# Per-half accumulation of four hidden products beside the up steps, and the first token half normalised first

### What is the reference?

```python
x = x + layernorm(ssm(layernorm(x)))        # u = x B^T; h_t = A h_(t-1) + u_t; y = h W^T + b
x = x + layernorm(ffn(layernorm(x)))
def ffn(x):                                 # weights ternary, s* a scale per output column
    h = silu(tlin(x, w1, s1)) * tlin(x, w2, s2)      # 256 -> 1024 (the up steps)
    h = gelu(tlin(h, h1, s1h))                       # 1024 -> 1024 (the third matrix)
    h = gelu(tlin(h, h2, s2h))                       # 1024 -> 1024
    return tlin(h, w3, s3)                           # 1024 -> 256
```

### What does the change do?

Four things. VectorE takes statistics and normalisation of t0's first half before the second half's statistics. Up steps of t0 turn through three PSUM banks instead of four, so that the fourth can hold a head mix; the second turn of half 1 goes to another bank. The head mixes are accumulated for one token half at a time: group q uses up step q's output and stands behind up step q + 3, for all 16 steps, with 256 columns instead of 512 per matmul. ScalarE's casts of the third matrix's first half move from up steps 11 to 15 to up steps 3 to 8. VectorE's other work keeps its places: weight checks behind up steps 11 and 12, t1's statistics behind 13, t1's normalisation behind 14. The counts of the warm-up products change.

```diff
-        side = [attn[0], attn[1], down[0], down[1]]
+        side = [attn[0], attn[1], down[1], ffn[3]]
...
-            return ffn[(i + 2) % 4][:, 0:HL], ffn[(i + 2) % 4][:, HL:L]
+            return ffn[(i + 2) % UP_BANKS][:, 0:HL], ffn[(i + 2) % UP_BANKS][:, HL:L]
+
+        def turn2_bank(t, h):
+            return down[0] if h and t.par == 0 else attn[h]
...
-        UP_CASTS = {11: (6,), 12: (7,), 13: (8,), 14: (9,), 15: (10, 11)}
+        UP_CASTS = {3: (6,), 4: (7,), 5: (8,), 6: (9,), 7: (10,), 8: (11,)}
...
-        WARM = (26, 8, 10, 8, 16)
+        WARM = (26, 18, 10, 4, 16)
...
-                        if i >= 4:
-                            pe.wait_ge(h0_done, up_no(t, i - 4))
-                        elif i >= 2:
-                            pe.wait_ge(mid_ready, block_no(t, i - 2))
+                        if i >= UP_BANKS:
+                            pe.wait_ge(h0_done, up_no(t, i - UP_BANKS))
+                        elif i >= 1:
+                            pe.wait_ge(mid_ready, block_no(t, i - 1))
...
-                def head_mixes(t, k):
-                    pe.wait_ge(h0_split, h0_no(t, k))
+                def head_mixes(t, q):
+                    h, k = divmod(q, KH)
+                    cols = half_cols(h)
+                    pe.wait_ge(h0_split, up_no(t, q))
                     if not exact:
                         pe.wait_ge(w_cast, CASTS_UP + k + 1)
                     for n in range(HEAD_MIXES):
-                        mm = mix_product(t, n, k)
-                        if k == KH - 1:
+                        mm = product(mix_bank(t, n)[:, cols], H1 + k * HID + n * P, h_op[0], k, cols,
+                                     q == 0, q == UP_STEPS[0] - 1)
+                        if q == UP_STEPS[0] - 1:
                             mm.then_inc(mix_done, 1)
...
                     up(t0, i)
-                    if i >= KH + LAG:
-                        head_mixes(t0, i - KH - LAG)
-                for k in range(KH - LAG, KH):
-                    head_mixes(t0, k)
+                    if i >= LAG:
+                        head_mixes(t0, i - LAG)
+                for q in range(UP_STEPS[0] - LAG, UP_STEPS[0]):
+                    head_mixes(t0, q)
...
-                for j in range(J):
-                    ln1_stats(t0, j)
-                for j in range(J):
-                    ln1(t0, j)
+                for h in range(2):
+                    for j in blocks_of(h):
+                        ln1_stats(t0, j)
+                    for j in blocks_of(h):
+                        ln1(t0, j)
```

More of the change, by code:

```diff
@@ L57, in ssm_ffn_kernel @@
     HEAD_MIXES = 4
+    UP_BANKS = 3
     UNIT_BUFS = 4
@@ L395, in product, with turn @@
                     return pe.matmul(bank, w, lo(op)[:, k, cols], start=False, stop=stop)
-                def turn(t, h, done, ready):
+                def turn(bank, t, h, done, ready):
                     for n, j in enumerate(blocks_of(h)):
@@ L401, in turn @@
                         for k in range(KD):
-                            mm = pe.transpose(attn[h][:, k * HL + n * P:k * HL + (n + 1) * P],
+                            mm = pe.transpose(bank[:, k * HL + n * P:k * HL + (n + 1) * P],
                                               normed[:, j, k * P:(k + 1) * P], ident[:, :])
@@ L461, in mix @@
                         pe.wait_ge(h0_done, up_no(t, KH - 2 + n // 2))
-                    elif n >= (4 if t.par else 8):
+                    elif n >= (4 if t.par else 7):
                         pe.wait_ge(gelu_done, mix_no(t, n - 4))
@@ L517, in one_pass @@
                 keep_warm(down[1], WARM[1])
-                turn(t0, 0, turn1_done, ln1_out)
+                turn(attn[0], t0, 0, turn1_done, ln1_out)
                 keep_warm(down[1], WARM[2])
@@ L526, in one_pass @@
                 readout(t0, 0, (0,))
-                turn(t0, 1, turn1_done, ln1_out)
+                turn(attn[1], t0, 1, turn1_done, ln1_out)
                 readout(t0, 0, (1,))
@@ L534, in one_pass @@
                 keep_warm(ffn[3], WARM[4])
-                turn(t0, 0, turn2_done, ln2_out)
+                turn(turn2_bank(t0, 0), t0, 0, turn2_done, ln2_out)
                 for j in blocks_of(1):
@@ L543, in one_pass @@
                     if i == SECOND_HALF:
-                        turn(t0, 1, turn2_done, ln2_out)
+                        turn(turn2_bank(t0, 1), t0, 1, turn2_done, ln2_out)
                     up(t0, i)
-                    if i >= KH + LAG:
-                        head_mixes(t0, i - KH - LAG)
-                for k in range(KH - LAG, KH):
-                    head_mixes(t0, k)
+                    if i >= LAG:
+                        head_mixes(t0, i - LAG)
+                for q in range(UP_STEPS[0] - LAG, UP_STEPS[0]):
+                    head_mixes(t0, q)
                 for n in range(HEAD_MIXES, MIXES):
@@ L557, in one_pass @@
                             pe.wait_ge(gelu_done, mix_no(t0, HEAD_MIXES - 1))
-                            turn(t1, h, turn1_done, ln1_out)
+                            turn(attn[h], t1, h, turn1_done, ln1_out)
                         if n == DRIVE:
@@ L565, in one_pass @@
                         if n == TURN2:
-                            turn(t1, h, turn2_done, ln2_out)
+                            turn(turn2_bank(t1, h), t1, h, turn2_done, ln2_out)
                 if not exact:
@@ L618, in turn2_hi @@
                     act.wait_ge(turn2_done, half_no(t, h))
-                    act.activation(hi(x_op)[:, :, half_cols(h)], attn[h][:, :].rearrange("p (k n) -> p k n", k=KD),
+                    act.activation(hi(x_op)[:, :, half_cols(h)], turn2_bank(t, h)[:, :].rearrange("p (k n) -> p k n", k=KD),
                                    ACT.Copy, scale=2.0 ** A_X).then_inc(x_hi, 1)
@@ L796, in x_lo @@
                     split(x_op, (slice(None), slice(None), half_cols(h)),
-                          attn[h][:, :].rearrange("p (k n) -> p k n", k=KD), A_X, x_split)
+                          turn2_bank(t, h)[:, :].rearrange("p (k n) -> p k n", k=KD), A_X, x_split)
                 def h0(t, i):
```

### What does the profiler show before the change?

One profiled execution on the slowest core, in us unless ns is written; L12 is line 12 of the kernel. 1 busy time (PEld: TensorE's weight loads), 2 busy tenths in 40 slices (PEclk: granted clock), 3 DMA queues, 4 the chain that ended last, 5 costly groups with the idle time before them and its releaser, 6 DMA issues.

```text
span 191.9 us, 2723 instructions; the slowest of 8 cores (190.8 to 191.9 us)
## 1 busy us (share of the span) xinstructions
PE 181.1 (94%) x1004; PEld 103.9 (54%) x1004; DVE 128.7 (67%) x326; ACT 77.8 (41%) x126; POOL 26.8 (14%) x75
## 2 busy tenths in 40 slices
PE   7799979999999999999999999999999999999940
PEld 7576858555457564454445556644444444444830
DVE  2549699996499496965996544658889642242790
ACT  3126769765996222131738445621121121322200
POOL 1506350023000043600000000011110000000140
PEclk9889999999999999999999999999999999999996
DMA  6999999994000000000000000000000000000011
GB/s 114 318 314 192 331 331 368 319 331 186 0 3 0 0 0 0 5 0 0 0 0 3 0 0 0 0 3 27 27 27 27 2 3 0 0 0 0 3 62 60
DMA packets 3908, 14.67 MB, mean 76 GB/s; under 512 B 561, under 2 KB 1585, under 8 KB 2482
## 3 DMA queue, kind: packets, MB, share of 16 engines
q1 hardware_dynamic: 3888, 14.44, 24.1%
q10 hardware_dynamic: 2, 0.00, 0.0%
HBM read 13.39 MB, written 1.05 MB: 75 GB/s over the span
## 4 chain that ended last, share of the span: by engine, by line
PE 87%; DVE 6%; DMA 2%; POOL 1%; issue 1%; POOLq 0%; SPq 0%; DVEq 0%
PE ffn L394 31%; PE ffn L395 31%; DMA x_io<-x_dram 2%; PE attn L410 2%; PE attn L402 2%; DVE stats L721 2%; PE down L410 2%; PE attn L394 2%; PE down L422 2%; PE down L395 2%; PE attn L395 2%; PE down L394 2%; PE down L496 2%; PE down L495 2%; PE ffn L422 1%
## 5 line engine op out<-in xcount | busy, mean ns | idle before, releaser
L394 PE MATMUL ffn<-h_op,w_f 128*128 128x512 f16 x224 | 84.9, 379 | 0.0
L395 PE MATMUL ffn<-h_op,w_f 128*128 128x512 f16 x224 | 84.9, 379 | 0.0
L654 ACT ACTIVATE full<-ffn,mix_scale 128x512 f32<-128x512 f32 x28 | 19.2, 687 | 70.7 <-PE ffn L395 70.7
L831 DVE TENSOR_SCALAR h_op<-full 128x512 f16<-128x512 f32 x32 | 13.6, 424 | 35.5 <-ACT full L654 35.2
L395 PEld LDWEIGHTS ffn<-h_op,w_f 128*128 128x128 f16 x224 | 21.9, 98 | 26.1
L394 PEld LDWEIGHTS ffn<-h_op,w_f 128*128 128x128 f16 x224 | 21.9, 98 | 25.9
L738 DVE SCALAR_TENSOR_TENSOR h_op<-full,h_op 128x512 f16<-128x512 f32 (+1 forms) x56 | 34.2, 610 | 1.3
L345 POOL TENSOR_TENSOR var_plus<-mean_var,eps 128x1 f32<-128x1 f32 x28 | 6.0, 216 | 152.4 <-DVE mean_var L723 152.1
L395 PE MATMUL ffn<-x_op,w_f 128*128 128x256 f16 (+1 forms) x96 | 26.4, 308 | 0.0
L394 PE MATMUL ffn<-x_op,w_f 128*128 128x256 f16 (+1 forms) x96 | 26.4, 308 | 0.0
L803 DVE SCALAR_TENSOR_TENSOR full<-ffn,gate_scale,full 128x256 f32<-128x256 f32 (+1 forms) x24 | 13.5, 564 | 8.9 <-ACT full L630 8.8
(11 more groups left out here) (94 smaller groups left out, 201.0 us busy)
## 6 DMA issues: line engine op xcount, KB each, us to landing
w_f<-w_dram SPq DMA_DIRECT2D x5, 1024.0 KB, 28.9
h_op<-w_dram SPq DMA_DIRECT2D x4, 1024.0 KB, 12.4
w_spare<-w_dram SPq DMA_DIRECT2D x2, 1024.0 KB, 21.8
x_io<-x_dram SPq DMA_DIRECT2D x4, 256.0 KB, 13.9
out_dram<-x_io SPq DMA_DIRECT2D x8, 128.0 KB, 1.7
bw_sb<-bw_dram SPq DMA_DIRECT2D x2, 256.0 KB, 5.7
rows_sb<-rows_dram SPq DMA_DIRECT2D x1, 256.0 KB, 15.6
cols_sb<-cols_dram SPq DMA_DIRECT2D x1, 17.0 KB, 5.5
```

What stands on the lines that cost most here:

```text
L394: pe.matmul(bank, w, hi(op)[:, k, cols], start=start, stop=False)
L395: return pe.matmul(bank, w, lo(op)[:, k, cols], start=False, stop=stop)
L654: act.activation(full[n % UNIT_BUFS][:, :], mix_bank(t, n)[:, :], ACT.Gelu, scale=mix_scale[:, layer, c:c + 1]).then_inc(gelu_done, 1)
L831: dve.tensor_scalar(hi(op)[part], full[n % UNIT_BUFS][:, :], 2.0 ** power, None, ALU.mult).then_inc(g_hi, 1)
```

### How long did it take before?

| | |
|---|---|
| device time, median of 3 runs | 194.59 us (193.93 to 220.5) |
| the profiled execution: time, span of its slowest core | 193.65 us, 191.9 us |
| TensorE (PE) busy | 181.1 us, 94% |
| VectorE (DVE) busy | 128.7 us, 67% |
| ScalarE (ACT) busy | 77.8 us, 41% |
| TensorE's share of the chain that ended last | 87% |
| TensorE's waits for the normalised blocks (turns) | 2.5 us in 3 waits; after the last of them, at 27.3 us, none |
| granted clock, 8 to 11 us / the rest of the first 33 us | 0.51 / 0.92 to 1.00 |

### Did it help?

New time over old: 1.0317, so slower.

The changed kernel takes 200.56 us (median of 4 runs, 199.94 to 200.7) against 194.26 us before: a ratio of 1.0317, 95% interval 1.0285 to 1.0348. It is slower by 6.3 us. One run of the kernel before took 220.5 us in a slower state of the chip; without it that kernel's median is 193.93 us, and the ratio is of fast runs alone.

The account below looks back on a forecast made before the run. TensorE, 94% busy and never waiting from 27.3 us, was taken as the bound. The stage ends 3.6 us later (nearer 2.7 with a spared clock drop, 5 with a new one); forecast 198.2 us, range 196.1 to 200.6.

Parts of the forecast that it names:

- VectorE's list behind up step 11: Gate product to last split: stays 12.75 us, including two 2.28 us weight checks and the other tile's statistics.
- the last split: End of VectorE's work for the stage: forecast near 53.5 us, with the stage ending near 54.7 us.
- new waits for the splits of the first two up steps: Second turn: products fill the 1.1 us wait but wait about as long for VectorE's splits of steps 0 and 1.
- 11.4 us of TensorE work: TensorE work left beside VectorE's list after up step 11, forecast at about 11.4 us instead of 17.5.
- three groups follow the last up step: Kernel before: three products of 1.73 us came last, the seventh starting at 47.61 us and the stage ending near 51.07.
- The order costs, not the shapes: Products: twice as many half-width matmuls cost the same, 0.109 us per 256 columns; what moves is the order.
- The start: Chain to first up step: first pair normalised at about 6.15 instead of 6.82 us, 0.7 us off.
- the spared lower clock: Stretch from 8 to 11 us, granted clock 0.51: more warm-up products may spare it, up to 1 us.
- The clock: Case of a new clock drop in the 2 us stalls: loss nearer 5 us.
- 3.6 us for the stage: Stage ends near 54.7 us, 3.6 us later; everything behind it is TensorE's and shifts by as much.

### Why was the prediction right, and which of its steps missed?

**The main cause.** The changed kernel loses its time because VectorE's list at the end of the up steps no longer fits beside TensorE's work. Behind up step 11 TensorE used to have four up steps and eight groups of head-mix products of 1.73 us, 17.3 us in all; the same count of groups is now half as wide, 0.87 us each, and leaves 10.5 us, since the rest has moved ahead of that step. VectorE still has 12.8 us to do from there on: two weight checks of 2.28 us, the other tile's four statistics and four normalisations, and the last splits among and behind them. On the slowest core TensorE waits 0.34, 1.80 and 1.58 us for splits, and its clock falls to the lower level in the last of these waits. The stretch from the first up step to the fifth output block, where the four head mixes are done, took 35.8 to 36.0 us instead of 30.1. With the checks and the other tile's work moved to up steps 5 to 12, and nothing else altered, the kernel took 193.8 us, a ratio of 0.9998 (0.9975 to 1.0021) to the kernel before. All of the loss is in where those instructions stand.

**Direction and mechanism: right.** The forecast said that VectorE's list behind up step 11 stays 12.75 us long, begins later and sets the end of the stage. It measured 12.77 us, and it began 20.3 us behind the first up step instead of 13.3, the 7.0 us of eight groups of 0.87. The forecast put the last split at 53.5 us; it ended at 54.67 us. That error of 1.2 us is the error of the start, below: the first up step was 0.6 us late instead of 0.7 early. Also right was that new waits for the splits of the first two up steps would be about as long as the 1.1 us wait that they replace: 0.63 and 0.73 us against 1.13. One figure beside it was loose: the forecast put 11.4 us of TensorE work beside VectorE's list, where four up steps and eight groups of 0.873 us make 10.5. The end of the stage was worked out from VectorE's list, and that figure did not enter it. Nor do three groups follow the last up step in the kernel before, as was written, but four (and four in the changed one).

**The order costs, not the shapes: right.** The forecast took twice as many matmuls of half the width for the same price, 0.109 us per 256 columns. The stretch from the first up step to the fifth output block is 30.1 to 30.2 us with the narrow matmuls once VectorE's list is out of the way, as with the wide ones before. The Trainium skill ("TensorE: Matmul & The Clock Gate", section "Back-to-back issue gap") gives N / 2.4 + 2.5 ns at the higher clock as the isolated gap of one matmul, which makes an estimate of 109 ns for 256 columns and 216 for 512. The traces agree with that, at 0.109 and 0.216 us. For a stream of pairs of a weight load and a matmul, as this kernel issues, the same section of the Trainium skill gives about 131 ns at 512 columns; here the traces differ, at 0.216 us.

**The start: missed.** The forecast took 0.7 us off the chain to the first up step, and up to 1 us more for the spared lower clock. The step that failed took the order of arrivals on one core for that of every core, and left out what the longer row of warm-up products costs. On the slowest core before, the second half of x came 2.0 us behind the first, so VectorE normalised the first pair 3.08 us after it began its statistics. On six of the eight cores before, VectorE found the second half there when it had done the first, and it took only 2.4 us; after the change it is 2.41 us on all. For those six there was nothing to gain. And on five of the eight cores of the changed kernel the longer row of 18 warm-up products, at half pace (2.10 us on the slowest core, 1.18 on another), held up the turn, the transposes of the normalised blocks: it started at 7.8 us, 0.5 to 1.2 us after the first pair had been normalised. Nor was the lower pace spared on the slowest core: the four drive products behind the turn took 2.02 us, as they had taken 2.04. On the slowest core the first up step came at 21.58 us, 0.64 us later than before instead of 0.7 or more earlier. In time it is a wash: with the old start put back the changed kernel took 200.91 us instead of 200.56, within what the runs resolve.

**The clock: named as a case, not in the likeliest sum.** The forecast gave 198.2 us with the clock steady, and said that a new fall in the 2 us waits would bring the loss near 5 us. The fall came. Its price in the stretch is measured twice. With small products put into the two long waits the groups behind them started at the same times within 0.01 us, but the stretch shrank from 35.96 to 34.34 us and the kernel from 200.56 to 198.17 us. And in the run with the old start put back two cores had the same three waits, one with the clock at 1.00 behind them and a stretch of 34.34 us, the other at 0.50 and 35.95 us. So it costs 1.6 us inside the stretch. On the slowest core the clock stayed low until 59.6 us, and the first five products of 512 columns behind the stretch started some 0.42 us apart instead of 0.22, which makes 1.0 us. Together that is 2.6 us, near the 2.4 us that the kernel gained when the waits were filled. The Trainium skill ("TensorE: Matmul & The Clock Gate", section "HAM oscillation — how this bites in real kernels") tells of a kernel in which each wait for a DMA, longer than the waits here, let the clock drop, so that the next matmuls started slowly. This trace agrees on what follows the drop, with 0.21 us between matmuls of 256 columns from 54.15 us on, where it was 0.11, and shows it with waits of 1.80 and 1.58 us.

**The sum.** On the slowest cores: 0.6 us at the start, where -0.7 to -1.7 was forecast; 4.2 us of waits in the stretch (0.34 + 1.80 + 1.58 us, and about 0.16 more for each, since the view counts from modelled ends that lie that much behind the next possible start), where the forecast's 3.6 us for the stage and the 0.7 it took off the start make 4.3; 1.6 us of clock in it; 0.4 us behind it, where the low clock cost 1.0 us but the rest of the span varies by 0.8 us from core to core even before (140.2 to 141.0 us). Unrounded that is 6.9 us of span. The forecast lay 2.4 us under the time, and only its upper edge of 200.6 us held it, by 0.04 us, which is luck: the cause was named, but the size was too small by the start and the clock.

### What carries over to other kernels?

When work moves forward on the engine that bounds a stage, look at what the other engines have queued up to that stage's end, not at how busy they are: VectorE was 67% busy, and 12.8 us of its list in the wrong place cost 6 us. Move its free-standing work (checks, the next tile's statistics) in the same edit, into the steps that have become longer. Here that gave the old time back (193.8 us) and no gain. A start should be judged on all cores, since one core's order of arrivals is not the next one's; and a wait of TensorE is priced together with the clock that can fall behind it.

### What did the runs show of the hardware?

- Whether the clock falls is not set by the waits alone. With the clock up, TensorE meets the same three things on every core of the changed kernel and of the run with the old start: a wait of 1.80 us, a group of 0.87 us and a wait of 1.58 us (where the clock has fallen by then, the group is longer and the last wait is 0.74 to 1.11 us). In the changed kernel the clock fell on all eight, on two of them (cores 1 and 4) as that group began or within it and on six behind it. With the old start it fell on four cores before or within that group, on two behind it, and on two, with waits of the same length, it stayed at 1.00. A single wait of 1.58 us, with the checks moved alone, left it at 1.00 on all eight. The Trainium skill ("TensorE: Matmul & The Clock Gate", section "What's actually happening") says that activity is watched in a window that runs freely of the kernel, so that the point of change differs from run to run; equal waits with both outcomes agree with that.
- The granted clock of the records does not show the pace at the start. On core 3 of the changed kernel 18 small products took 2.10 us at a granted clock of 1.00, and on core 7 1.18 us, also at 1.00. From 8 to 11 us the column reads 0.51 on core 2 of the kernel before and 1.00 on core 3 of the changed one, though the four drive products there took 2.04 and 2.02 us. The pace of equal matmuls tells the level there, the column does not.
- Small products in a wait cost nothing here, where they ended before the awaited split: 28 of them ran from 49.56 to 51.29 us, and the group behind them started at 51.53 us, against 51.52 us without them.
